# Audio tower with routed experts: the order of the last attention result of the first turn, of the gate weight, and a last tile whose tail is cut in three

### What does this kernel compute?

```python
h = _L0_tok_ref(x, kernel)               # gated convolution of window 3 and a scan
n = layernorm(h); h = h + softmax(n @ n.T) @ n * n          # attention inside a sequence
h = h + ffn(layernorm(h))                # the kernel takes ffn(n) as n
# attention across the 8 sequences, for each position and each of 8 heads of 16
q, k, v = split(layernorm(h) @ W.T + b)
s = (q . k) * 16 ** -0.5;  s = where(s == 0, -inf, s)
h = h + softmax(s) @ v
# experts: 8, width 512, one for each token
n = layernorm(h); p = softmax(n @ Wg + bg)
e = argmax(p);    xs = n * max(p)
y = relu(xs @ W1[e] + b1[e]) @ W2[e] + b2[e]
h = h + y[argsort(e)]
```

### Which lines change?

It has three parts. In turn 0 the last weighted sum of the turn, `pv(2, 3)`, and its copy stand ahead of the second projection of tile 1 and its copies, as they already do in the later turns; VectorE's `sums(2, 0)` stands behind the first pooled sum of values instead of ahead of it. In the turns from 2 on, `route_weight(i - 2)` stands behind both pooled sums of values instead of between them. In the last tile the four sequences of GpSimd's half are cut in two parts of two: residual, moments, scales, normalisation, transposes, gate, routing and weight are done for each part by itself, so three parts instead of two, and the first of the new parts has its residual and moments ahead of the second pooled sum.

```diff
@@ -155,7 +155,7 @@
 
 
         OWN, PAIR_KV = SEQS // 2, 2
-        GROUP_L = (slice(0, OWN), slice(OWN, SEQS))
+        GROUP_L = (slice(0, OWN), slice(OWN, SEQS), slice(OWN, OWN + 2), slice(OWN + 2, SEQS))
         early = ctx.enter_context(ExitStack())
         expo = [sb(f"expo{u}", [P, POS, P], scope=early) for u in range(2)]
         pv_sb = [sb(f"pv_sb{u}", [P, SEQS, D + 1], scope=early) for u in range(2)]
@@ -265,9 +265,11 @@
             def half1(i, g):
                 return 2 * i + g, GROUP_L[g]
 
+            LAST_GROUPS = (0, 2, 3)
+
             def parts3(i):
                 last = POS - 1
-                return [(last, GROUP_L[0]), (last + 1, GROUP_L[1])] if i == last else [(i, ALL_L)]
+                return [(last + n, GROUP_L[g]) for n, g in enumerate(LAST_GROUPS)] if i == last else [(i, ALL_L)]
 
             def done3(i):
                 return parts3(i)[-1][0] + 1
@@ -302,7 +304,7 @@
                     t_order += [("g", i - 2, 0), ("g", i - 2, 1)]
                 if i + 1 < POS:
                     t_order += [("q", i + 1, 1)]
-            t_order += [("g", i, g) for i in (POS - 2, POS - 1) for g in range(2)]
+            t_order += [("g", POS - 2, g) for g in range(2)] + [("g", POS - 1, g) for g in LAST_GROUPS]
 
             SHARED = POS - 1
 
@@ -351,7 +353,7 @@
                     def store_h(i):
                         n = P if i < POS - 1 else T_LAST
                         sp.wait_ge(h3_own, i + 1)
-                        sp.wait_ge(h3_pool, i + 1)
+                        sp.wait_ge(h3_pool, i + 1 if i < POS - 1 else i + 2)
                         sp.dma_start(h_rows[i * P:i * P + n], h3[i % 2][0:n]).then_inc(h3_stored[i % 2], 16)
 
                     def store_expert_rows(i):
@@ -618,8 +620,9 @@
                         turn = t_turn(*what)
                         group = GROUP_L[what[2]]
                         act.wait_ge(t_done, turn + 1)
+                        n = group.stop - group.start
                         act.activation(nTw[:, group, :].rearrange("p a b -> p (a b)"),
-                                       t_ps[:], ACT.Copy).then_inc(t_copied, 1)
+                                       t_ps[:, 0:n * P], ACT.Copy).then_inc(t_copied, 1)
 
                     def apply(dst, src, bias, scale, ready, ls, done=True):
                         for l in range(ls.start, ls.stop):
@@ -751,8 +754,6 @@
                                 n2_of(i + 1, 1)
                             if j == i + 2 and l == early_half(i):
                                 copy_t("q", i + 1, 1)
-                        if i == 0:
-                            keep_keys_values(1, 1)
                         copy_pv(*turn[-1])
                         if i in (2, 3):
                             copy_t("q", i + 1, 1)
@@ -766,8 +767,7 @@
                             copy_t("g", i - 2, 1)
                             n2_of(i + 1, 1)
                             copy_t("q", i + 1, 1)
-                        if i >= 1:
-                            keep_keys_values(i + 1, 1)
+                        keep_keys_values(i + 1, 1)
                         if i >= 2:
                             gate_exp(*parts3(i - 2)[0])
                     expert_rows(last - 3, last - 3, ALL_L)
@@ -781,16 +781,16 @@
                     n3_of(last - 1, last - 1, ALL_L)
                     copy_t("g", last - 1, 0)
                     copy_t("g", last - 1, 1)
-                    n3_of(last, *parts3(last)[0])
-                    copy_t("g", last, 0)
-                    n3_of(last, *parts3(last)[1])
-                    gate_exp(*parts3(last - 1)[0])
-                    copy_t("g", last, 1)
+                    for g, part in zip(LAST_GROUPS, parts3(last)):
+                        n3_of(last, *part)
+                        if g == LAST_GROUPS[-1]:
+                            gate_exp(*parts3(last - 1)[0])
+                        copy_t("g", last, g)
                     expert_rows(last - 1, last - 1, ALL_L)
-                    for k, ls in parts3(last):
-                        gate_exp(k, ls)
-                    for k, ls in parts3(last):
-                        expert_rows(last, k, ls)
+                    for part in parts3(last):
+                        gate_exp(*part)
+                    for part in parts3(last):
+                        expert_rows(last, *part)
 
                 @block.vector
                 def _(dve):
@@ -953,9 +953,10 @@
                         row_moments(h1, stats1, moments1, ls).then_inc(m1_ready, 1)
 
                     def moments_h3(i, k, ls):
-                        dve.wait_ge(h3_own, i + 1)
+                        if ls.start == 0:
+                            dve.wait_ge(h3_own, i + 1)
                         if ls.stop > OWN:
-                            dve.wait_ge(h3_pool, i + 1)
+                            dve.wait_ge(h3_pool, i + 1 + max(0, k - SHARED - 1))
                         if i >= 1:
                             dve.wait_ge(bias3_ready, done3(i - 1))
                         row_moments(h3[i % 2], stats3, moments3, ls).then_inc(m3_ready, 1)
@@ -1041,12 +1042,12 @@
                                           ALU.add).then_inc(h3_own, 1)
                         dve.wait_ge(h3_own, i + 1)
 
-                    def last_residual(i):
+                    def last_residual(i, n, ls):
                         dve.wait_ge(h2_ready, 2 * i + 2)
-                        dve.wait_ge(pool_summed, 4 * i + 4)
+                        dve.wait_ge(pool_summed, 4 * i + 3 + n)
                         dve.wait_ge(h3_stored[i % 2], 16 * (i // 2))
                         dve.wait_ge(n3_ready, done3(i - 2))
-                        dve.tensor_tensor(h3[i % 2][:, OWN:], h_all[:, i, OWN:], pool_att[:],
+                        dve.tensor_tensor(h3[i % 2][:, ls], h_all[:, i, ls], pool_att[:, 2 * n:2 * n + 2],
                                           ALU.add).then_inc(h3_pool, 1)
 
                     def route(i, k, ls):
@@ -1134,23 +1135,29 @@
                         third_residual(i)
                         if i == last:
                             moments_h3(i, *parts3(i)[0])
-                        if i + 2 < POS:
+                        if 0 < i and i + 2 < POS:
                             sums(i + 2, 0)
                         if 2 <= i < last:
                             route(i - 2, *parts3(i - 2)[0])
                         pool_values(i, 0)
+                        if i == 0:
+                            sums(2, 0)
+                        if i == last:
+                            last_residual(i, 0, parts3(i)[1][1])
+                            moments_h3(i, *parts3(i)[1])
+                        pool_values(i, 1)
                         if 2 <= i < last:
                             route_weight(i - 2, *parts3(i - 2)[0])
-                        pool_values(i, 1)
-                    last_residual(last)
-                    (k0, own_half), (k1, pool_half) = parts3(last)
-                    moments_h3(last, k1, pool_half)
+                    own_part, first_part, last_part = parts3(last)
+                    last_residual(last, 1, last_part[1])
+                    moments_h3(last, *last_part)
                     route(last - 1, *parts3(last - 1)[0])
-                    route(last, k0, own_half)
+                    route(last, *own_part)
                     route_weight(last - 1, *parts3(last - 1)[0])
-                    route(last, k1, pool_half)
-                    route_weight(last, k0, own_half)
-                    route_weight(last, k1, pool_half)
+                    route(last, *first_part)
+                    route(last, *last_part)
+                    for part in parts3(last):
+                        route_weight(last, *part)
 
                 @block.tensor
                 def _(pe):
@@ -1249,9 +1256,9 @@
                         turn = t_turn(*what)
                         if turn >= 1:
                             pe.wait_ge(t_copied, turn)
-                        for m in range(OWN):
-                            last = pe.transpose(t_ps[:, m * P:(m + 1) * P], src[:, OWN * what[2] + m, :],
-                                                ident[:])
+                        group = GROUP_L[what[2]]
+                        for m, l in enumerate(range(group.start, group.stop)):
+                            last = pe.transpose(t_ps[:, m * P:(m + 1) * P], src[:, l, :], ident[:])
                         last.then_inc(t_done, 1)
 
                     def project(i, g):
@@ -1285,15 +1292,15 @@
                         transpose_4(nw, "q", i, g)
 
                     def transpose_n3(i, g):
-                        parts = parts3(i)
-                        pe.wait_ge(n3_ready, parts[min(g, len(parts) - 1)][0] + 1)
+                        part = LAST_GROUPS.index(g) if i == POS - 1 else 0
+                        pe.wait_ge(n3_ready, parts3(i)[part][0] + 1)
                         transpose_4(n3_of_tile(i), "g", i, g)
 
```

(11 more changed lines are left out.)

### What does the profiler show before the change?

The page is one execution under the profiler, slowest core; times in us unless marked ns, Lnnn a source line. Parts: engine busy times, 40 slices in busy tenths (PEclk is TensorE's granted clock), DMA queues, the critical chain, the costliest instruction groups (busy, mean ns, idle before and its releaser), DMA issues. The chain is left out here.

```text
span 550.0 us, 10438 instructions
## 1 busy us (share of the span) xinstructions
PE 429.3 (78%) x3106; PEld 397.9 (72%) x3106; DVE 411.9 (75%) x870; ACT 313.4 (57%) x765; POOL 324.4 (59%) x361
## 2 busy tenths in 40 slices
PE   3979989899968969979978956440623699999995
PEld 3979989898868868778778755230523599999994
DVE  6687785464499399999899999999949356555654
ACT  3446666665845745757567656425352466667660
POOL 3645753125497588998978988864415777740000
PEclk9989999999997989889899997755555599999998
DMA  5111070000000010010020020020048456765562
GB/s 156 29 29 29 29 222 1 0 2 1 2 1 0 1 40 1 1 40 0 2 77 1 1 76 2 0 77 0 17 118 236 120 170 198 215 207 170 158 180 78
DMA packets 37316, 36.96 MB, mean 67 GB/s; under 512 B 7228, under 2 KB 26844, under 8 KB 37132
## 3 DMA queue, kind: packets, MB, share of 16 engines
q1 hardware_dynamic: 35612, 32.82, 20.1%
q0 software_dynamic: 1504, 3.08, 2.4%
q10 hardware_dynamic: 144, 0.38, 0.3%
HBM read 27.00 MB, written 9.27 MB: 66 GB/s over the span
## 5 line engine op out<-in xcount | busy, mean ns | idle before, releaser
L1230 PE MATMUL scores_ps<-nT_all 128*128 128x128 f32 x576 | 77.4, 288 | 4.9 <-ACT values L668 3.3
L1230 PEld LDWEIGHTS scores_ps<-nT_all 128*128 128x128 f32 x576 | 73.8, 204 | 7.0 <-ACT values L668 3.9
L1239 PE MATMUL pv_ps<-n_aug,expo 128*128 128x129 f32 x576 | 75.9, 283 | 2.0 <-ACT pv_sb L615 2.0
L1239 PEld LDWEIGHTS pv_ps<-n_aug,expo 128*128 128x128 f32 x576 | 71.8, 200 | 3.2 <-ACT expo L606 1.7
L482 POOL TENSOR_TENSOR pool_products<-queries_keys 128x1024 f32<-128x1024 f32 x24 | 56.2, 2362 | 11.6 <-ACT values L674 8.9
L492 POOL TENSOR_TENSOR pool_products<-pool_probs,values 128x1024 f32<-128x1024 f32 x24 | 55.6, 2350 | 8.4 <-DVE pool_probs L1005 8.4
L1584 PE MATMUL y_ps<-w_now,hidden_T 128*128 128x128 f32 x432 | 59.6, 281 | 1.3 <-DVE y_bias L1755 0.9
L1574 PE MATMUL hT_ps<-xT_sorted,w_now 128*128 x432 | 58.7, 280 | 0.7 <-ACT w_now L1633 0.7
L606 ACT ACTIVATE expo<-scores_ps,shift_col 128x384 f32<-128x384 f32 x96 | 52.8, 574 | 8.0 <-PE scores_ps L1230 5.9
L1535 POOL DMA_INDIRECT h_all<-expert_rows,source x47 | 47.1, 1002 | 16.6 <-issue 10.1
L1584 PEld LDWEIGHTS y_ps<-w_now,hidden_T 128*128 128x128 f32 x432 | 52.3, 191 | 4.6 <-issue 3.5
(11 more groups left out here) (227 smaller groups left out, 1021.2 us busy)
## 6 DMA issues: line engine op xcount, KB each, us to landing
w_now<-w SPq DMA_DIRECT2D x54, 256.0 KB
expert_rows<-h_all SPq DMA_DIRECT2D x6, 512.0 KB, 4.1
out<-y SPq DMA_DIRECT2D x46, 64.0 KB
x_in<-xT SPq DMA_DIRECT2D x7, 375.0 KB, 3.0
h_rows<-h SPq DMA_DIRECT2D x5, 512.0 KB, 3.2
w_sb<-w SPq DMA_DIRECT2D x1, 2048.0 KB, 8.4
h_all<-expert_rows,source POOLq DMA_INDIRECT x47
tokw_sb<-tok_w SPq DMA_DIRECT2D x3, 192.0 KB, 4.4
```

The costliest lines, as they stand in the source:

```text
L1230: last = pe.matmul(bank[:, m * P:(m + 1) * P], nT_all[:, l, at:at + P], nT_all[:, l, j * P:(j + 1) * P], start=True, stop=True)
L1239: last = pe.matmul(pv_ps[:, 0:D + 1], expo[l % 2][:, m, :], n_aug[:, l, m, :], start=(m == 0), stop=(m == POS - 1))
```

### How long did it take before?

| | |
|---|---|
| time, median of three runs | 552.61 us (551.09 to 554.95) |
| the profiled execution's own time | 551.82 us |
| its span in the profile | 550.0 us |
| busy: PE, DVE, ACT, POOL | 429.3, 411.9, 313.4, 324.4 us |
| 174 to 198 us (turn 0): busy PE, DVE, ACT, POOL | 22.10, 14.57, 16.27, 18.13 us of 24 |
| 198 to 362 us: busy PE, DVE, ACT, POOL | 123.03, 156.60, 100.72, 145.97 us of 164 |
| 362 to 411 us (last tile): busy PE, DVE, ACT, POOL | 16.51, 40.79, 19.30, 17.69 us of 49 |
| 411 to 430 us (counting, start of the gather) | PE 6.12, DVE 17.27 us of 19 |
| 430 to 550 us (experts): busy PE, DVE | 111.21, 63.63 us of 120 |

### Did it help?

Run time went down by 1.0%.

The changed kernel takes 546.69 us (median of four runs, 546.07 to 547.19) against 552.25 us for the kernel before: ratio 0.9896, interval 0.9873 to 0.9918. That is 5.6 us less. The profiled execution took 546.07 us, with a span of 544.3 us.

What follows compares the result with a forecast made beforehand. VectorE was taken to bound the kernel where the change acts, busy 156.6 of 164 us. Gains of 3.3 + 1.8 + 1.6 = 6.7 us gave 545.9, taken as 546.3 us for TensorE's lateness; range 543.5 to 550.0.

Steps and rivals of the forecast that it cites:

- Turn 0, 3.3 us: In turn 0 VectorE's wait for the copy of pv(2, 3) shrinks, and the next scores start at 189.2 instead of 192.52.
- the strongest way to a slower kernel: Later projection delays GpSimd's score products, the gains of turns 0 and 2 vanish, third routing and weight cost 2.2 us: 554 us.
- Turn 2, 1.8 us: In turn 2 a pooled sum of 2.2 us covers VectorE's 1.81 us wait for the gate's exponentials: 1.8 us gained.
- other turns have no such wait: Outside turn 2, VectorE has no wait for the gate's exponentials like the one of 1.81 us there.
- Last tile, 1.6 us: Last gate done near 403.3; four VectorE routings from 398.3 and two weights; expert rows start near 406.3 instead of 407.93.
- only starts earlier: Behind the pipeline, the counting and the experts only start earlier, so the gain there should reach the end of the pipeline.
- TensorE being late out of turn 0: TensorE leaves turn 0 about 1 us later and may be waited for once: 546.3 us taken instead of 545.9.

### Why was the prediction right, and where one step was wrong?

The main cause of the gain is VectorE's wait in turn 0: the new order of that turn alone made the pipeline of tiles 3.06 us shorter, of 6.24 us in all. The prediction said that VectorE bounds the pipeline of tiles and that three waits of it go: 3.3 us in turn 0, 1.8 us in turn 2 and 1.6 us in the last tile, 6.7 us in all, for 546.3 us. The kernel took 546.69 us against 552.25.

**Turn 0, 3.3 us: right.** VectorE had waited 9.29 us for the copy of the last attention result of the turn, which stood behind a projection on TensorE. With the new order of this turn alone the kernel took 548.68 us (ratio 0.9932, interval 0.9915 to 0.9950), and the next scores started 3.25 us earlier, held by the last values copy, as was forecast; 3.06 us of it were left at the end of the pipeline. Moving only TensorE's and ScalarE's work gave 2.37 us of this, so the rest, 0.7 us, is VectorE's pooled sum moved into the wait. In the prediction the later projection was the strongest way to a slower kernel. Beyond the wait for its last values copy, 1.35 us, which the forecast had counted, it cost little: VectorE's wait for GpSimd's score products rose only from 0.31 to 0.48 us in turn 1.

**Turn 2, 1.8 us: right in size.** A wait of 1.8 us for the gate's exponentials was to be covered by a pooled sum, by taking the gate's weight behind both sums. That move alone shortened the pipeline by 1.54 us (551.02 us, ratio 0.9976, interval 0.9964 to 0.9988), as 0.29 us came back as a wait for the gate's logits in turn 3, and putting it back into the changed kernel cost 1.87 us, 1.53 of it in the pipeline. What the prediction did not say is where the wait comes from. ScalarE reaches the exponentials behind the copies of a projection. In the kernel before the matmuls of one sequence of that projection took 1.49 us while the granted clock was 0.50 (its lower level, 1.2 GHz), and 0.81 us at 1.00 (2.4 GHz):

```profile
258.00:262.00 4.00, 3.71 (x33) 3.50 (x33) 3.93 (x4) 3.72 (x9) 4.00 (x4) 1.00 0.00 0
267.00:270.00 3.00, 3.00 (x7) 1.53 (x6) 2.90 (x4) 1.37 (x4) 2.84 (x4) 0.50 0.00 0
271.00:274.00 3.00, 3.00 (x28) 3.00 (x27) 1.98 (x3) 2.76 (x9) 2.23 (x2) 1.00 0.00 0
```

(Windows of the kernel before: from and to, length, busy PE, PEld, DVE, ACT, POOL, then the granted clock and DMA.)

Less than 1 us ahead of the drop TensorE had waited 0.69 us for a copy of ScalarE; the changed kernel has the same wait of 0.69 us at this place and no drop, so these rows do not say what started it. In the kernel with three parts alone turn 2 ran at the higher clock and turn 3 at the lower one, and the wait of 1.82 us had moved to turn 3. So the prediction's "other turns have no such wait" held for the execution that it had read. In every profiled kernel that had the weight between the sums and a projection of turn 2 or 3 at the lower clock, that turn paid the wait, and the other had 0.13 us or less. In the profiled execution of the changed kernel both ran at the higher clock, with the exponentials done at 267.05, about when the first sum ended: that trace alone would say, wrongly, that the move is worth nothing.

**Last tile, 1.6 us: right in the tile, and given back after it.** With a last part of two sequences the last gate was done 0.8 us before VectorE could take it, and VectorE's four routings in a row set the end, as forecast. From the tile's own residual to the last expert rows it took 16.75 us instead of 18.40, so 1.65 us less. But with the three parts alone the kernel took 551.86 us, ratio 0.9984 (0.9968 to 1.0001), and hardly gained.

**The step that failed** is that the expert stage behind "only starts earlier". It starts 6.24 us earlier, counted from VectorE's second sum of GpSimd's score products in turn 0, and it is 1.22 us longer: from the first to the last addition to `y` it takes 105.28 us instead of 104.45, and up to the first one 0.3 us more, which varies by over 1 us between kernels in no order that goes with the change. All kernels with the three parts show 105.24 to 105.60 us from the first to the last addition, all without them or the memsets 104.09 to 104.52. Sixteen more instructions on VectorE ahead of this stage are enough for that, even if they compute nothing that is used: with the three parts alone the trace has 740 records of VectorE there instead of 724, and the kernel before with 16 idle memsets, which has 740 too, showed 105.63 us, with TensorE's waits at the same turns of the loop, and took 553.78 us (ratio 1.0020, interval 1.0007 to 1.0034). The waits of TensorE for VectorE that the trace with the memsets shows at the first two of the places where it falls back come to 0.7 us of its 1.2; the rest appears mostly as later additions. The additions fall back by about 0.36 us after every eight expert pairs at first, and eight pairs are 124 instructions of VectorE in the trace. That VectorE's stream is held up at nearly fixed distances, and that the place decides whether TensorE must wait, fits this: the kernel before has such longer steps as well, and 16 instructions, about as many as one pair has, bring most of them one pair earlier. What holds it up was not shown, nor that it is the fetching of instructions. The Trainium skill, "Runtime: NRT & Kernel Launch", section "Instruction fetch mechanics", says that instructions are fetched in blocks of 256 while the engine runs and that crossing a block is mostly hidden. Here the longer steps came about every 124 instructions, and up to 0.38 us of one was not hidden. No run shows that they are such crossings; if they are, this case differs from the page in both, and the measurement decides.

The time still came out within 0.4 us of the forecast, and part of that is luck. Its 6.7 us, less 0.4 for TensorE being late out of turn 0, were taken off a time of 552.61 us, and stand against 5.6 us measured between the medians of 552.25 and 546.69: the gain is 0.7 us smaller than forecast, and the lower time of the kernel before hides half of that. Between the two profiled spans, 550.0 and 544.3 us, the account is 6.24 us gained in the pipeline, 1.22 given back in the expert stage, and 0.68 us from the stretch ahead of the pipeline, which the change does not touch. The added gains of the parts in the pipeline, 3.06 + 1.54 + 1.45 = 6.05 us, are close to the 6.24 of all three together, so the parts hardly interact.

### What carries over to other kernels?

When one engine is busy throughout a pipeline, list its few remaining waits: each is worth its length, up to the next thing that the engine then waits for, and a result that this engine needs belongs ahead of work that it needs later. Look for what else differs in the waits of several executions before a wait is called absent: here one of 1.8 us went with a drop of the matrix clock from turn to turn. And after an edit that adds instructions to an engine, compare the later stages as well, since an untouched loop can change by about 1% of its length; a control with the same number of idle instructions tells this from the edit itself.

### What did the hardware show that was not expected?

Sixteen one-column memsets, 0.22 us in all and placed in a wait of 12.4 us, made the kernel about 1.5 us slower (interval 0.4 to 1.9 us), 1.2 us of it by stretching a loop that begins about 300 us later from 104.45 to 105.63 us. And the wait for the gate's exponentials had nearly the same length, 1.73 to 1.82 us, in each of six kernels, though in one of them it was in another turn.
